# One pass for values and sums in the last attention, with three PSUM banks for S and two for T

## The chip, the cores and the metric

The kernel runs on one core of a Trainium2 chip. The metric is device time in microseconds (us) of one launch. Engines are named PE (TensorE: matmuls, and PEld its weight loads), DVE (VectorE), ACT (ScalarE), POOL (GpSimd) and SP, the queue that issues most DMA transfers.

## The reference

Sixteen sequences of 750 x 128 become 375 tokens of 512/256 features, pass two transformer layers with 8 heads of 32, then a third attention with 16 heads of 16, a causal mask and ALiBi slopes, and at last a layer that sends each token to one of eight experts:

```python
x = relu(x.reshape(B, 375, 256) @ W1.T + b1) @ W2.T + b2
for l in range(2):                       # layers 0 and 1: 8 heads of 32, no mask
    h = ln(x); q, k, v = heads(h @ Wq.T), heads(h @ Wk.T), heads(h @ Wv.T)
    x = x + softmax(q k^T / sqrt(32)) v @ Wo.T
    x = x + relu(ln(x) @ Fw1.T) @ Fw2.T
q, k, v = split(layernorm(x) @ w_in.T)   # last attention: 16 heads of 16
x = x + softmax(q k^T / 4 + alibi, causal) v @ w_out.T
s = layernorm(x); chosen = argmax(s @ gate_w.T)
x = x + s + expert_w[chosen] @ s
```

## The kernel before

All activations of a sequence are three tiles of 125 tokens (`NT = 3`, `TT = 125`, `T = 375`). The work is cut into steps (`"qk"`, `"S"`, `"T"`, `"pv"` and so on), which `network()` lists with a cost, the engine, what they need and which buffers they take and drop. `plan()` plays this network once on the host and writes down an order for each engine's queue (`ORDER`), the buffer of each step (`SLOT`) and who had it before (`BEFORE`); the kernel is then emitted in that order, each engine in its own queue, with semaphore waits where a step needs another. Among ready steps the most urgent goes first; the urgency of a step is the start of its sequence, which `PACE` sets (so many us between one sequence and the next), plus the length of the chain, less what remains behind the step. There are three passes over the sixteen sequences: pass 0 (input and layer 0), pass 1 (layer 1) and pass 2, `FIN` (last attention and experts). Several sequences are always in work at once. The steps of one attention group, four heads at a time (two groups per sequence in passes 0 and 1, four in FIN):

- `fill` (SP): queries and keys come by DMA from a DRAM scratch, where `spill` put them, into one of four `qk_st` buffers. In FIN the fills come in pairs, and each ends with a small transfer from `ali`.
- `S` (PE, L1084; in FIN also the mask by L1089): scores with queries on partitions, into a PSUM bank of kind S; `mx` (DVE, L1597) takes the row maxima and frees the bank. `nm` (PE, L1106) and `nr` (ACT, L1357) put the maxima as extra rows beside the queries.
- `T` (PE, L1119): scores again with keys on partitions, less the maxima, into a bank of kind T; `ex` (ACT, L1370) writes exp of it to `stage` and frees the bank. In FIN `cz` (POOL, L1849) clears what lies above the diagonal.
- `pv` (PE): for each of the three key tiles four matmuls of 32 output columns with the values as weights (L1149, bank `o`), and four with ones as weights (L1153, bank `d`), which give the softmax sums. In FIN a pair of groups goes into the same two banks: a head has 16 values, the weights hold the values of one group in 16 of 32 columns and zeros in the other 16 (the zeros are written by `vz` on POOL), and the matmuls of the second group add to the first. `ones_pv` has three forms for that.
- `sums` (ACT, L1381 and L1384): Ln and Exp(-x) of the sums; `nrm` (DVE, L1504): times that; `nh` and `nl` split the result in two fp32r parts (ACT L1308, POOL L1794); `wo` and all other large products are three fp32r matmuls each (L976).

PSUM has eight banks. `BANKS` caps each kind: S 2, T 3, o 1, d 1, all others (`g`) 3.

The first twelve sequences of FIN only keep their rows. When all twelve are kept, the tokens are sorted by expert (`cum`, `ix`), and 43 tiles of 128 tokens go through: `gx` (L1826) and `gw` (L1831) gather rows and weights, `put` (L1839) scatters the result, all three indirect DMAs in POOL's queue. Sequences 12 to 15 of FIN are worked on between these tiles and multiply with all experts directly (`moe`, twelve steps of six matmuls 125x512 each, added by DVE at L1638).

Of the kernel before, what the change touches and what calls it, by code (L numbers as in the profile page):

```python
# [16 lines left out]
T = S // 2  # L17
# [26 lines left out]
BANKS = {"S": 2, "T": 3, "o": 1, "d": 1, "g": 3}  # L44
# [16 lines left out]
V_B1, V_G1, V_H1, V_G2, V_H2, V_BQ, V_F1 = 0, 4, 8, 12, 16, 20, 28  # L61
# [50 lines left out]
PACE = {0: 10, 1: 10, FIN: 10}  # L112
# [8 lines left out]
def network():  # L121
# [33 lines left out]
    for p, s in itertools.product((0, 1, FIN), range(NB)):  # L155
# [64 lines left out]
        for g in range(G):  # L220
# [15 lines left out]
            first, final = (g % 2 == 0, g % 2 == 1) if fin else (True, True)  # L236
            p1 = None
            for kt in range(NT):
# [242 lines left out]
class Count:  # L481
# [5 lines left out]
    def add(self, key, n=1):  # L487
# [5 lines left out]
           "x_hi", "r_hi", "hi", "vf_done", "nm_row", "exp", "den", "ln_log", "ln_rstd", "sc_done", "w_split_hi",  # L493
           "r_done", "lo", "v_done", "x_done", "s_max", "ln_st", "ln_mv", "h_done", "gate", "hot", "w_split_lo",
           "sorted", "m_done",
           "lnb_ok", "bias_ok",
           "x_lo", "r_lo", "x_bias", "v_zero", "causal")


def tower_kernel(nc, xT, w, small, alibi, out):  # L500
    with ExitStack() as ctx:
# [40 lines left out]
        ones_pv = const[:, 7 * D + 36:7 * D + 132].rearrange("p (n k) -> p n k", n=3)  # L542
# [60 lines left out]
        for k in ORDER["act"]:  # L603
# [13 lines left out]
            if st == "ex":  # L617
                c["exp"].add(at)
            if st == "sums":
                c["den"].add((at, 0))  # L620
                c["den"].add((at, 1))
# [7 lines left out]
        for k in ORDER["dve"]:  # L629
# [43 lines left out]
        for k in ORDER["pool"]:  # L673
# [7 lines left out]
            if st == "vz":  # L681
                c["v_zero"].add(at, 2)
# [6 lines left out]
        for k in ORDER["sp"]:  # L689
# [17 lines left out]
        zeroed, zeroed_p, consts, ident_ok, vec_in, row_in, rank_in, ali_in = (sem(x) for x in (  # L707
            "zeroed", "zeroed_p", "consts", "ident_ok", "vec_in", "row_in", "rank_in", "ali_in"))
# [17 lines left out]
        def bank_read(*tag):  # L726
# [23 lines left out]
            if kind == "o":  # L750
                return "r_done", ("n", *was[1])
            if kind == "d":
                return "den", (was[1], 0)
# [1185 lines left out]
```

## Time and profile before

| | |
|---|---|
| median of 3 runs | 2234.58 us (2228.29 to 2238.73) |
| profiled execution: time, span | 2235.16 us, 2233.4 us |
| mean granted TensorE clock | 0.957 of 2.4 GHz |
| PE busy | 2068.2 us, 93% |
| DVE busy | 1472.1 us, 66% |
| ACT busy | 1197.6 us, 54% |
| POOL busy | 630.0 us, 28% |
| DMA engines, mean | q1 43.4%, 119 GB/s |

The span is the time between the first and the last instruction of the core; 1.8 us of the execution lie around it. The three passes follow one another: pass 0 up to about 700 us, pass 1 to about 1250, FIN after it; the sort is near 1920, and the tiles and the last sequences take the rest.

### The profile page before, as it was taken

Reading aid. Unit: us, or ns where it says so; the run is one execution under the profiler, and the core shown is the slowest. Engines: PE = TensorE matmul, PEld = TensorE weight load, DVE = VectorE, ACT = ScalarE, POOL = GpSimd, SP = SyncE. Lnnn points to the kernel's source line nnn. Section 1 sums busy time; section 2 is a strip of 40 time slices with the busy share of each in tenths; the row PEclk is TensorE's granted clock in tenths of the full one; section 3 lists DMA queues with packets and bytes.
Section 4 is the critical chain, followed back from the end, with each engine's and each line's share of the span. In section 5 each row is a group of like instructions: output and inputs, shape, how many; then the busy total and the mean of one; then the engine's idle time right before and its main releaser. Section 6 shows DMA issues by size and latency. Waiting matters only on the chain.

```text
span 2233.4 us, 41962 instructions
## 1 busy us (share of the span) xinstructions
PE 2068.2 (93%) x15894; PEld 1561.9 (70%) x15894; DVE 1472.1 (66%) x3511; ACT 1197.6 (54%) x2668; POOL 630.0 (28%) x649
## 2 busy tenths in 40 slices
PE   4899999999998999999999899999999999888777
PEld 4777777777776676666666677777777777666455
DVE  5667767767778477777776665656655665765456
ACT  2366565555554666565665565655666566332322
POOL 2312223223321121121111122222222222144666
PEclk9999999999999899999999999999999999898788
DMA  3553443344355427644545555555565555235342
GB/s 112 144 142 97 133 118 84 91 131 112 102 136 147 125 78 202 156 132 119 160 123 136 122 116 132 104 115 111 117 124 112 111 121 122 48 77 126 110 129 82
DMA packets 117280, 265.87 MB, mean 119 GB/s; under 512 B 19609, under 2 KB 79770, under 8 KB 117065
## 3 DMA queue, kind: packets, MB, share of 16 engines
q1 hardware_dynamic: 108137, 238.09, 43.4%
q0 software_dynamic: 8944, 25.11, 3.9%
q8 instruction: 127, 2.08, 0.4%
q14 instruction: 72, 0.59, 0.1%
HBM read 163.17 MB, written 103.42 MB: 119 GB/s over the span
## 4 chain that ended last, share of the span: by engine, by line
PE 71%; DMA 10%; DVE 7%; issue 4%; POOL 3%; ACT 3%; SPq 1%; POOLq 0%; DVEq 0%; ACTq 0%
PE ps L976 26%; PE ps L1119 11%; PE ps L1149 10%; PE ps L1084 9%; PE ps L1153 8%; DMA qk_st<-ali 3%; DVE const L1597 3%; DMA xres<-xkeep 2%; PE ps L1051 2%; PE ps L1089 2%; PE ps L1106 1%; SPq L905 1%; POOL stage L1831 1%; DMA out_dram<-stage,const 1%; ACT qk_st L1357 1%
## 5 line engine op out<-in xcount | busy, mean ns | idle before, releaser
L1597 DVE TENSOR_REDUCE const<-ps 125x1 f32<-125x375 f32 (+2 forms) x1216 | 644.6, 561 | 268.2 <-PE ps L1089 162.7
L1370 ACT ACTIVATE stage<-ps 125x375 f32<-125x375 f32 (+1 forms) x1216 | 543.6, 502 | 309.8 <-PE ps L1119 302.0
L1084 PE MATMUL ps<-qk_st 96*125 96x376 f32 (+2 forms) x1536 | 428.5, 346 | 27.7 <-DMA qk_st<-ali 13.7
L1119 PE MATMUL ps<-qk_st 100*125 100x376 f32 (+2 forms) x1536 | 408.0, 344 | 13.3 <-ACT qk_st L1357 5.9
L1084 PEld LDWEIGHTS ps<-qk_st 96*125 96x125 f32 x1536 | 261.7, 192 | 128.6 <-issue 65.2
L1119 PEld LDWEIGHTS ps<-qk_st 100*125 100x125 f32 x1536 | 254.5, 192 | 97.5 <-issue 46.5
L1149 PE MATMUL ps<-stage,vs 125*32 125x375 f32 (+2 forms) x3072 | 289.2, 449 | 13.2 <-POOL stage L1849 10.3
L1153 PE MATMUL ps<-stage,const 125*32 125x375 f32 (+2 forms) x3072 | 280.3, 437 | 0.0
L976 PE MATMUL ps<-a_hi,w_lo 128*128 128x376 f32 (+2 forms) x608 | 212.0, 349 | 33.6 <-DVE w_lo L1451 23.6
L1357 ACT CAST qk_st<-ps 4x750 fp32r<-4x750 f32 x256 | 189.5, 776 | 87.9 <-PE ps L1106 85.0
L1794 POOL TENSOR_TENSOR a_lo<-rt,a_hi 128x375 fp32r<-128x375 f32 x96 | 95.1, 990 | 465.9 <-ACT a_hi L1308 465.6
L1849 POOL TENSOR_SCALAR_AFFINE_SELECT stage<-stage 125x500 f32<-125x500 f32 x192 | 122.0, 640 | 347.6 <-ACT stage L1370 347.3
L976 PE MATMUL ps<-w_hi,a_lo 128*125 128x256 f32 (+1 forms) x672 | 210.6, 313 | 2.5 <-POOL a_lo L1794 2.0
L976 PE MATMUL ps<-a_lo,w_hi 128*128 128x376 f32 (+2 forms) x608 | 206.3, 339 | 0.0
L976 PE MATMUL ps<-a_hi,w_hi 128*128 128x376 f32 (+2 forms) x608 | 206.3, 339 | 0.0
L1810 POOL TENSOR_TENSOR xres<-xres,const 125x768 f32<-125x768 f32 x64 | 117.0, 1828 | 298.8 <-DVE hn L1555 298.8
L976 PE MATMUL ps<-w_hi,a_hi 128*125 128x256 f32 (+1 forms) x672 | 200.9, 299 | 0.0
L976 PE MATMUL ps<-w_lo,a_hi 128*125 128x256 f32 (+1 forms) x672 | 200.8, 299 | 0.0
L1153 PEld LDWEIGHTS ps<-stage,const 125*32 125x32 f32 x3072 | 101.1, 113 | 110.1 <-issue 100.0
L1794 POOL TENSOR_TENSOR b_lo<-rt,b_hi 128x375 fp32r<-128x375 f32 (+1 forms) x96 | 94.9, 992 | 208.5 <-ACT b_hi L1300 208.0
L1524 DVE TENSOR_TENSOR xres<-ps,xres 125x256 f32<-125x256 f32 x240 | 99.3, 417 | 77.2 <-PE ps L976 75.7
L976 PEld LDWEIGHTS ps<-a_hi,w_lo 128*128 128x128 f32 (+2 forms) x608 | 110.4, 182 | 50.1 <-issue 32.4
(135 smaller groups left out, 3371.9 us busy)
## 6 DMA issues: line engine op xcount, KB each, us to landing
qk_st<-scr SPq DMA_DIRECT2D x192, 376.0 KB
scr<-b_hi SPq DMA_DIRECT2D x192, 188.0 KB, 2.0
scr<-b_lo SPq DMA_DIRECT2D x192, 188.0 KB, 2.2
qk_st<-scr SPq DMA_DIRECT2D x192, 188.0 KB
xkeep<-xres SPq DMA_DIRECT2D x32, 384.0 KB
xres<-xkeep SPq DMA_DIRECT2D x32, 384.0 KB, 3.2
hn<-xT_dram SPq DMA_DIRECT2D x16, 375.0 KB, 5.4
keep<-hn SPq DMA_DIRECT2D x12, 360.0 KB
```

Of the source, the lines that this page charges most:

```text
L976: mm = pe.matmul(dst, st[a], mv_[b], start=k == 0, stop=k == n - 1)
L1084: mm = pe.matmul(bank(*k)[0:TT, cols * x:cols * (x + 1)], q_st[n][0:MROW, j + x, TT * i:TT * i + TT], k_st[n][0:MROW, j + x, 0:cols], star ...
L1119: mm = pe.matmul(bank(*k)[0:TT, (TP - q0) * x:(TP - q0) * (x + 1)], k_st[n][0:MROW + 4, j + x, TT * kt:TT * kt + TT], q_st[n][0:MROW + 4, ...
L1149: pe.matmul(bank("o", two)[32 * j:32 * j + 32, q0:T], vs[SLOT["V", J]][0:TT, col + 32 * j:col + 32 * j + 32], src[0:TT, j, q0:T], start=fi ...
L1153: mm = pe.matmul(bank("d", two)[32 * j:32 * j + 32, q0:T], ones_pv[0:TT, 1 + g % 2 if p == FIN else 0, :], src[0:TT, j, q0:T], start=first ...
L1357: act.copy(q_st[SLOT["qk", U]][r:r + 4, 2 * h:2 * h + 2, 0:T], bank("nm", U)[r:r + 4, None, 0:T].to_broadcast([4, 2, T])).then_inc(sems["n ...
L1370: act.activation(pt[SLOT["pt", (U, kt)]][0:TT, j:j + w, q0:T], src[:, :, q0 % 2:q0 % 2 + T - q0], ACT.Exp, scale=SCALE[p]).then_inc(sems[" ...
L1524: dve.tensor_tensor(xres[n][0:TT, i, :], bank(*tag)[0:TT, 0:D], xres[n][0:TT, i, :], ALU.add).then_inc(sems["x_done"], 1)
L1597: dve.tensor_reduce(nmx[n][0:TT, 4 * i + j:4 * i + j + w], bank("S", *at)[0:TT, 0:w * cols].rearrange("p (x n) -> p x n", x=w)[:, :, 0:n_] ...
L1794: pool.tensor_tensor(lo, rt[SLOT["rt", tag]][0:hi.shape[0], 0:T], hi.bitcast(F32), ALU.subtract).then_inc(sems["r_lo"], 1)
L1810: pool.tensor_tensor(xres[n][0:TT], xres[n][0:TT], row[r][0:TT, None, :].to_broadcast([TT, NT, D]), ALU.add).then_inc(sems["x_bias"], 1)
L1849: pool.affine_select(out=pd, in_=pd, compare_op=ALU.is_ge, fill=0.0, base=0, pattern=[[0, 4], [1, TT]], channel_multiplier=-1).then_inc(se ...
```

## The change

In FIN the 16 columns beside each head's values hold ones in place of zeros. The first group of a pair goes into bank `o`, the second into bank `d`, so that each of them holds values in one half of every 32 partitions and sums in the other half; the four matmuls with `ones_pv` are gone from FIN (passes 0 and 1 keep them). `keep` (ACT, new) copies bank `o` twice out of PSUM with a 0/1 scale per partition: sums half to `rden`, values half to `rt`. `join` (DVE, new) adds the other group's halves from bank `d` to both. `swap` (DVE, new) exchanges the halves of 16 partitions in `rden`; then `sums`, `nrm`, `nh`, `nl` as before, but `sums` and `nrm` now read SBUF only. Beside it, `BANKS` goes to S 3, T 2, g 4, and `PACE` from 10 to 15 in all passes, and the plan, which decides the order on all engines, is made anew.

```diff
-BANKS = {"S": 2, "T": 3, "o": 1, "d": 1, "g": 3}
+BANKS = {"S": 3, "T": 2, "o": 1, "d": 1, "g": 4}
-PACE = {0: 10, 1: 10, FIN: 10}
+PACE = {0: 15, 1: 15, FIN: 15}
...
-                pv = add(("pv", U, kt), "pe", n / 300 + .03, e + v, pv, mode="cols",
-                         take=[("bank", ("o", two)), ("bank", ("d", two))] if first and kt == 0 else [],
+                pv = add(("pv", U, kt), "pe", n / (600 if fin else 300) + .03, e + v, pv, mode="cols",
+                         take=[] if kt else [("bank", (x, two)) for x in ("od"[g % 2] if fin else "od")],
...
-                    for j in range(4):
-                        mm = pe.matmul(bank("d", two)[32 * j:32 * j + 32, q0:T],
-                                       ones_pv[0:TT, 1 + g % 2 if p == FIN else 0, :], src[0:TT, j, q0:T],
-                                       start=first and kt == 0, stop=final and kt == NT - 1)
+                        mm = pe.matmul(bank(into, two)[32 * j:32 * j + 32, q0:T],
+                                       vs[SLOT["V", J]][0:TT, col + 32 * j:col + 32 * j + 32], src[0:TT, j, q0:T],
+                                       start=kt == 0, stop=kt == NT - 1)
+                    if p != FIN:
+                        for j in range(4):
+                            mm = pe.matmul(bank("d", two)[32 * j:32 * j + 32, 0:T], ones_pv[0:TT, 0:32], src[0:TT, j, 0:T],
+                                           start=kt == 0, stop=kt == NT - 1)
...
+                if kind == "keep":
...
+                    act.activation(rden[SLOT["rd", at]][:], bank("o", at)[:, 0:T], ACT.Copy, scale=second_half
+                                   ).then_inc(sems["kept"], 1)
...
+                    act.activation(rt[SLOT["rt", ("n", J, x)]][:, 0:T], bank("o", at)[:, 0:T], ACT.Copy, scale=first_half
+                                   ).then_inc(sems["kept"], 1)
...
+                if kind == "join":
...
+                    for to, half in ((rden[SLOT["rd", at]][:], first_half), (rt[SLOT["rt", ("n", J, x)]][:, 0:T], second_half)):
+                        dve.scalar_tensor_tensor(out=to, in0=bank("d", at)[:, 0:T], scalar=half, in1=to, op0=ALU.mult,
+                                                 op1=ALU.add).then_inc(sems["joined"], 1)
+                if kind == "swap":
...
+                    dve.stream_shuffle(t, t, [(y + 16) % 32 for y in range(32)]).then_inc(sems["joined"], 1)
...
-                        pool.memset(v_view(J)[:, :, r, :, 1 - r, :], 0.0).then_inc(sems["v_zero"], 1)
+                        pool.memset(v_view(J)[:, :, r, :, 1 - r, :], 1.0).then_inc(sems["v_one"], 1)
```

First place: PE's queue of before where pass 0 ends and pass 1 begins. `qk_st 125x376` at L1084 is one S step; what follows "waits" is what it waits for (s_max: that DVE has read the bank; st_in: a fill).

```order
L1084 MATMUL ps<-qk_st 125x376 [waits s_max,st_in2]
L1084 MATMUL ps<-qk_st 125x376 [waits s_max] x3
L1084 MATMUL ps<-qk_st 125x376 [waits x_done]
L1084 MATMUL ps<-qk_st 125x376 [waits s_max] x2
L1051 MATMUL ps<-unit_r,hn 128x125 [waits h_done,x_done]
L1051 MATMUL ps<-unit_r,hn 128x125 x2
L1084 MATMUL ps<-qk_st 125x376 [waits s_max] x2
L1051 MATMUL ps<-unit_r,hn 128x125 [waits s_max]
L1051 MATMUL ps<-unit_r,hn 128x125 x2
L1084 MATMUL ps<-qk_st 125x376 [waits s_max] x3
```

These rows are part of 35 S steps in a row with no T step among them. The changed kernel has at the same point, where the last sequence of pass 0 and the first of pass 1 are in work, S (L1099 there) and T (L1134 there) in turn:

```order
L1099 MATMUL ps<-qk_st 125x376 [waits v_done,st_in1]
L1099 MATMUL ps<-qk_st 125x376 [waits s_max] x2
L1134 MATMUL ps<-qk_st 125x376 [waits x_done]
L1121 MATMUL ps<-unit_r,const 100x125 [waits x_done]
L1121 MATMUL ps<-unit_r,const 100x125 x2
L1099 MATMUL ps<-qk_st 125x376 [waits s_max]
L1134 MATMUL ps<-qk_st 125x376 [waits exp]
L1134 MATMUL ps<-qk_st 125x376 [waits s_max]
L1165 MATMUL ps<-stage,vs 32x375 x4
L1170 MATMUL ps<-stage,const 32x375 x4
```

Apart from the start of the program, the longest stretch of S steps without a T step is 35 before and 16 in the changed kernel.

Second place: the end of POOL's queue, before. L1839 is a scatter of a tile, L1826 and L1831 are its gathers, L1803 adds the normed rows of sequence 15 to its residual, which stands before its expert products.

```order
L1803 TENSOR_TENSOR xres2<-xres2,hn1 125x768
L1826 DMA stage1<-keep,const 128x512
L1831 DMA stage1<-exp_rows_dram,const 128x512
L1839 DMA out_dram<-stage2,const 4500x256
L1839 DMA out_dram<-stage3,const 4500x256
L1839 DMA out_dram<-stage0,const 4500x256
L1826 DMA stage2<-keep,const 128x512
```

In the changed kernel (L1886 scatter, L1896 the mask of the last attention, L1841 `nl`, L1850 the same addition) the queue ends so:

```order
L1896 AFFINE_SELECT stage2<-stage2 125x4x125
L1886 DMA out_dram<-stage1,const 4500x256
L1896 AFFINE_SELECT stage0<-stage0 125x4x125
L1896 AFFINE_SELECT stage2<-stage2 125x4x125
L1886 DMA out_dram<-stage3,const 4500x256
L1841 TENSOR_TENSOR a_lo2<-rt1,a_hi2 128x375
L1850 TENSOR_TENSOR xres2<-xres2,hn2 125x768
```

All tiles now stand ahead of the last attention group's end; before, eighteen rows with tiles followed L1803 of sequence 15. In PE's queue the rows behind the last `pv` step fall from 198 to 108.

Third place: DVE's queue in FIN. Before, `nrm` is one row, which waits for PE and ACT:

```order
L1504 TENSOR_TENSOR rt<-ps,rden 128x375 [waits r_lo,o_full,den]
```

In the changed kernel a pair of groups has four (L1546 `join`, L1552 `swap`, L1536 `nrm`), with row maxima (L1644) between:

```order
L1546 SCALAR_TENSOR_TENSOR rden<-ps,vec,rden 128x375 [waits o_full,kept]
L1546 SCALAR_TENSOR_TENSOR rt<-ps,vec,rt 128x375
L1644 TENSOR_REDUCE const<-ps 125x2 [waits s_full]
L1610 TENSOR_TENSOR a_lo<-ps,a_hi 128x375 [waits hi]
L1644 TENSOR_REDUCE const<-ps 125x1 [waits s_full] x2
L1552 STREAM_SHUFFLE rden<-rden 128x375 [waits joined]
```

## Rows read from the trace of the kernel before

**Rows 1.** Busy time by stretch: start:end, width, each engine, PEclk, DMA, GB/s

```profile
0.00:100.00 100.00, 63.73 (x375) 62.03 (x376) 62.30 (x153) 26.09 (x50) 31.73 (x33) 0.95 0.39 119
200.00:700.00 500.00, 495.16 (x3610) 373.89 (x3609) 357.80 (x851) 284.33 (x639) 143.35 (x117) 1.00 0.42 113
700.00:1400.00 700.00, 663.89 (x4856) 476.35 (x4854) 484.28 (x1175) 412.42 (x939) 135.78 (x126) 0.96 0.52 133
1400.00:1900.00 500.00, 487.52 (x4622) 376.39 (x4620) 298.95 (x709) 306.64 (x683) 135.35 (x191) 1.00 0.55 115
1920.00:2233.00 313.00, 241.66 (x1515) 185.65 (x1515) 180.56 (x412) 94.19 (x198) 163.90 (x165) 0.82 0.36 96
```

**Rows 2.** The chain that ended last, all of it: two pieces, one sequence apart

```profile
1604.17 5.24 DMA qk_st<-ali
1648.53 5.41 DMA qk_st<-ali
```

**Rows 3.** The chain from 1555 to 1604 us: pieces of three `pv` steps

```profile
1573.18 0.77 PE ps L1149 x8
1573.95 0.63 PE ps L1153 x8
...
1577.68 0.56 PE ps L1149 x8
1578.24 0.42 PE ps L1153 x8
...
1580.59 0.35 PE ps L1149 x8
1580.94 0.21 PE ps L1153 x8
```

**Rows 4.** The sums' matmuls by the line L1153, 1290 to 1920 and then to the end

```profile
L1153 PE MATMUL ps<-stage,const x1320: 270/374/833, 1294.7 to 1918.0; 125*32 125x375 f32 x63, 125*32 125x250 f32 x63, 125*32 125x125 f32 x63
L1153 PE MATMUL ps<-stage,const x216: 270/415/833, 1946.2 to 2174.3; 125*32 125x375 f32 x36, 125*32 125x250 f32 x36, 125*32 125x125 f32 x36
```

**Rows 5.** Groups by line and form, 1500 to 1700 us, mean ns after the comma

```profile
L1370 ACT ACTIVATE stage<-ps 125x375 f32<-125x375 f32 x68 | 28.5, 481 | 3.1 <-PE ps L1119 2.6
L1327 ACT CAST a_hi<-ps 128x375 fp32r<-128x375 f32 x18 | 8.1, 476 | 8.5 <-PE ps L1051 8.5
L1504 DVE TENSOR_TENSOR rt<-ps,rden 128x375 f32<-128x375 f32 x9 | 4.9, 542 | 1.5 <-ACT rden L1384 1.5
```

**Rows 6.** Busy time in three stretches where pass 0 ends

```profile
700.00:720.00 20.00, 16.02 (x97) 13.85 (x94) 18.50 (x45) 5.61 (x12) 1.42 (x2) 0.96 0.51 149
720.00:740.00 20.00, 17.00 (x91) 13.99 (x91) 13.44 (x33) 10.87 (x23) 5.61 (x4) 0.70 0.30 104
740.00:760.00 20.00, 17.36 (x112) 8.64 (x112) 2.72 (x6) 9.43 (x23) 0.98 (x1) 0.74 0.66 155
```

**Rows 7.** The chain from 695 to 765 us: start, us, what

```profile
710.38 6.62 DMA qk_st<-scr
...
719.63 0.91 DVE const L1597 x2
...
722.33 1.00 DVE const L1597 x2
...
747.74 6.52 DMA qk_st<-scr
```

**Rows 8.** POOL by line, from 1940 to 2174.1, then to the end

```profile
L1826 POOL DMA_INDIRECT stage<-keep,const x32 | 33.6, 1050 | 37.5 <-PE ps L1153 19.8 <-DMA out_dram<-stage,const 11.8 <-issue 5.9
L1831 POOL DMA_INDIRECT stage<-exp_rows_dram,const x32 | 33.2, 1037 | 13.2 <-issue 12.3 <-DVE stage L1759 0.6 <-ACT stage L1370 0.3
L1839 POOL DMA_INDIRECT out_dram<-stage,const x31 | 31.6, 1019 | 35.5 <-DVE stage L1759 21.7 <-issue 8.4 <-DMA out_dram<-stage,const 5.4
...
L1839 POOL DMA_INDIRECT out_dram<-stage,const x13 | 13.7, 1057 | 8.1 <-DVE stage L1759 5.2 <-issue 3.0
L1831 POOL DMA_INDIRECT stage<-exp_rows_dram,const x11 | 11.5, 1043 | 3.8 <-issue 3.5 <-DMA out_dram<-stage,const 0.3
L1826 POOL DMA_INDIRECT stage<-keep,const x11 | 11.4, 1037 | 5.2 <-issue 2.6 <-DMA out_dram<-stage,const 2.3 <-PE ps L1153 0.3
```

**Rows 9.** DVE and POOL in order of time from 2170 us: start, us

```profile
2207.22 2.11 DVE L1638 SCALAR_TENSOR_TENSOR xres<-ps,hot,xres 125x256 f32<-125x256 f32 x4
...
2229.20 0.98 POOL L1839 DMA_INDIRECT out_dram<-stage,const  x1 [3.03 <-DVE stage L1759]
```

**Rows 10.** The chain near 2024 us: sixty matmuls of 512 columns

```profile
2024.19 12.55 PE ps L976 x60
```

More of the change, by code:

```diff
@@ L541, in tower_kernel @@
         idx, widx = (row[R_B2][:, at:at + ST].bitcast(U32) for at in (0, 64))
-        ones_pv = const[:, 7 * D + 36:7 * D + 132].rearrange("p (n k) -> p n k", n=3)
+        ones_pv = const[:, 7 * D + 36:7 * D + 132]
+        first_half, second_half = (vec[:, V_HALF + x:V_HALF + x + 1] for x in range(2))
         unit_r, mask_r = sb("unit_r", [128, 128], F32R), sb("mask_r", [128, 2, TT + 1], F32R)
@@ L618, in tower_kernel @@
                 c["exp"].add(at)
+            if st == "keep":
+                c["kept"].add(at, 2)
             if st == "sums":
@@ L649, in tower_kernel @@
                 c["s_max"].add(at)
+            if st == "join":
+                c["joined"].add((at, 0))
+                c["joined"].add((at, 1))
+            if st == "swap":
+                c["joined"].add((at, 2))
             if st == "bs":
@@ L750, in bank_read @@
             if kind == "o":
-                return "r_done", ("n", *was[1])
+                return ("kept", was[1]) if was[1][0][0] == FIN else ("r_done", ("n", *was[1]))
             if kind == "d":
-                return "den", (was[1], 0)
+                return ("joined", (was[1], 1)) if was[1][0][0] == FIN else ("den", (was[1], 0))
             if kind == "score":
@@ L1133, in _ @@
                                 pe.wait_ge(*due)
-                    two = (J, g // 2) if p == FIN else U
-                    first, final = (g % 2 == 0, g % 2 == 1) if p == FIN else (True, True)
+                    two, into = ((J, g // 2), "od"[g % 2]) if p == FIN else (U, "o")
                     q0 = TT * kt if p == FIN else 0
@@ L1141, in _ @@
                                 pe.wait_ge(*due)
-                        if first:
-                            if due := new(*bank_read("o", two)):
-                                pe.wait_ge(*due)
+                        if due := new(*bank_read(into, two)):
+                            pe.wait_ge(*due)
+                        if p != FIN:
                             if due := new(*bank_read("d", two)):
@@ L1346, in _ @@
                         act.wait_ge(*due)
-                    if due := new("v_zero", (J,)):
+                    if due := new("v_one", (J,)):
                         act.wait_ge(*due)
@@ L1375, in _ @@
                     n = SLOT["rd", (J, x)]
-                    if due := new("o_full", ((J, 2 * x + 1 if J[0] == FIN else x), NT - 1)):
-                        act.wait_ge(*due)
-                    if BEFORE["rd", (J, x)] is not None:
-                        if due := new("r_done", ("n", *BEFORE["rd", (J, x)])):
+                    if J[0] == FIN:
+                        if due := new("joined", (at, 2)):
                             act.wait_ge(*due)
-                    act.activation(rden[n][:], bank("d", two)[:, 0:T], ACT.Ln).then_inc(sems["den"], 1)
+                    else:
+                        if due := new("o_full", ((J, x), NT - 1)):
+                            act.wait_ge(*due)
+                        if BEFORE["rd", (J, x)] is not None:
+                            if due := new("r_done", ("n", *BEFORE["rd", (J, x)])):
+                                act.wait_ge(*due)
+                    act.activation(rden[n][:], rden[n][:] if J[0] == FIN else bank("d", two)[:, 0:T], ACT.Ln
+                                   ).then_inc(sems["den"], 1)
                     if due := new("den", (at, 0)):
```

71 lines of the change are left out of this document (45 added, 26 removed).

## The prediction

> **What bounds the kernel now.** I read the busy times by stretch first [rows 1]. From 200 to 700 us (pass 0) PE is busy for 495.2 of 500 us at the full 2.4 GHz; no other engine is above 72%. From 1400 to 1900 (FIN, the last attention) it is busy for 487.5 of 500 us, with DVE at 60% and ACT at 61%. So in these stretches the time is the sum of PE's columns, and a matmul that goes away gives its own time back. Two stretches are different. From 700 to 1400 PE is idle for 36.1 us, and the mean granted clock is 0.96: 0.04 x 700 = 28 us more are lost to the lower of its two levels, 1.2 GHz. That makes 64 us that better cover could win back. From 1920 on PE is busy for 241.7 of 313 us at 0.82; there tiles and the last sequences wait for one another, and a matmul less is worth less than its time.
>
> Next the chain that ended last. It comes back to the small fill from `ali` once per sequence, at 1604.17 and 1648.53 [rows 2]: one sequence of FIN takes 44.4 us. Inside it the chain shows what each `pv` step costs: values 0.77, 0.56 and 0.35 us for the three key tiles, sums behind them 0.63, 0.42 and 0.21 us [rows 3].
>
> **What is removed.** FIN has 16 sequences x 4 groups x 3 key tiles = 192 pieces of sums; the records agree, 1320 + 216 = 1536, eight to a piece [rows 4]. By the chain a group's three pieces take 0.63 + 0.42 + 0.21 = 1.26 us, and 64 groups 80.6 us. I take the pieces of the chain, since the busy time of a row counts the overlap of neighbours again. Of the 192 pieces 165 (69 us) lie ahead of 1920, where PE is the bound, and 27 (11 us) in the tail.
>
> The pieces are not halves of a pair: the values cost 0.14 us more than the sums for each width [rows 3], and that is paid once, on entering the form with 32 output columns. The Trainium skill (TensorEngine Tiling (Array Packing), Key Properties) says that a change of tiling mode drains TensorE. The trace agrees with 0.14 us; whoever halved 0.77 + 0.63, 0.56 + 0.42 and 0.35 + 0.21 would get 1.47 us a group and 94 us in all, and with the switch left in place it is 80.6.
>
> **What is added.** Per pair of groups, 32 pairs: `keep` is two ACT copies of 128x375 from PSUM, nearest row 476 ns [rows 5], 0.95 us; `join` two DVE operations with one PSUM input, nearest row `nrm` at 542 ns, 1.08 us; `swap` one DVE pass over 128x375 in SBUF. No shuffle is in this trace: its bounds are nothing and two such DVE passes, 1.08 us; I take the one row it is nearest to, the same width on the same engine, 0.55. That is 1.9 us of ACT and 3.3 us of DVE per sequence. Both lie off PE's path: per sequence of 44.4 us DVE has 26.5 us of work and ACT 27.2 (their shares in [rows 1]). Without the sums a sequence takes 44.4 - 5.0 = 39.4 us; DVE then has 29.8 of them and ACT 29.1. If that cover were gone, 32 x 1.63 = 52 us of DVE would lie open. What is late next is the pair's result: from the last `pv` to Ln it now passes join and swap and the row maxima queued between them on DVE (three or four of about 0.5 us [rows 7]), about 4 us in all. Who waits for it is `nh`, `nl`, `wo`; two or three other sequences are in work then, so it costs nothing until the last pair of the program. There the queue is empty, and it costs 0.54 x 2 + 0.55 + hops, 2 us.
>
> **What is moved.** The third bank for S, the second for T and PACE give a new order on all engines. Where pass 0 ends, PE's queue of before has 35 S steps with no T step among them. Each S needs DVE's maxima of the one two before it, and two maxima take 0.91 to 1.00 us in the chain, while PE starves: 3.98, 3.00 and 2.64 us of idle in three stretches of 20 us, at clocks of 0.96, 0.70 and 0.74 [rows 6, 7]. Idle and lost clock together are 9.6 + 0.8 + 6.0 + 5.2 = 22 us in these 60. The chain has two fills of 6.6 us in it there [rows 7]. In the new order S and T alternate at this point, with three banks for S, and work of the older pass is left to cover the fills. Pass 1 lost the other 42 us in short gaps of the same kind. Bounds: nothing of the 64 us comes back, or all of it. The trace shows S waiting for DVE where it loses time, which is what the third bank is for, but fills and waits on latency stay; I take half, 32 us.
>
> Against it stands T with two banks: T may run only two ahead of exp. A piece of exp takes 481 ns [rows 5]. In a run of four T steps with nothing between, the third would wait one exp more than with three banks; there are 192 such runs in passes 0 and 1 and as many part runs in FIN. At worst 384 x 0.48 = 184 us. The new order has hardly any run of T longer than two, so I cost it at nothing; PE has S, L976 and `pv` to put between.
>
> **The tail.** Before, 59 us lie between the last piece of sums (2174.3) and the end (2233.4), and 35 of the 129 indirect DMAs of the tiles with them [rows 4, 8]. In the new order the tiles stand ahead of the last group's end, and the last sequence goes alone: 33 us of latency from its last `pv` to its first expert sum (2174.3 to 2207.2 [rows 9]), less up to 8 for the tile work that stood between; 72 matmuls of 512 columns at 12.55 / 60 = 0.209 us, 15 us [rows 10]; 4 us from 2229.2 to the end [rows 9]; the 2 us above. That is 46 to 54 us, 5 to 13 less than 59. But the 35 DMAs go ahead of it: 36.6 us busy and 9 us of issue [rows 8], 46 us. From 1940 to 2174 POOL was busy for 124 of 234 us, so they fit, if PE keeps its slots moving. Bounds -13 and +41; I take -9 and 18 of the 46 uncovered, so +9. What the 11 us of sums give back here is in the 80.6 and is the first part that could fail.
>
> **The sum.** 2235.2 (the profiled execution, 0.6 above the median of the runs) - 80.6 - 32 + 9 = 2131.6, so 2132 us.
>
> **Rivals.**
> Only the columns go: the plan's order is no better at the passes' edges. For it: gaps by latency (the fills of 6.6 us) need no bank. 2235.2 - 80.6 + 9 = 2164.
> All of it goes: 64 us come back and the tail closes up: 2235.2 - 80.6 - 64 - 13 = 2078. For it: 22 of the 64 us sit at one place that the order visibly mends.
> FIN gets another bound, so that the change does not do what it says: the sequence cannot fall to 39.4 us, since the fill from `ali` is in the chain once per sequence at 5.2 to 5.4 us [rows 2], and DVE works nearly 30 of 39.4 us in bursts. If half of the 69 us ahead of 1920 is lost to it: 2132 + 35 = 2167, with no recovery at the edges 2199. The Trainium skill (TensorEngine Tiling (Array Packing), PSUM Bottleneck) warns that packing speeds up TensorE but not the evacuation of PSUM, which is this case; DVE at 60% before speaks against it.
> Slower: T with two banks. If 70% of the worst 184 us comes true, PE stands in front of exp in all passes: 2132 + 129 = 2261. It decides the sign from 56% on (103 of 184). Against it: ACT was busy for 57 to 61% only, and T rarely stands in runs.
>
> **How the numbers follow.** Forecast 0.45, columns only 0.25, all of it 0.14, another bound in FIN 0.11, slower by T 0.05. The time is the likeliest case's, 2132 us, its own range 2110 to 2155. The whole range goes from 2082 to 2188: the low end holds most of the full recovery, the high end the columns with an open tail (2235.2 - 80.6 + 41 = 2196, less a little) and most of the other bound. A measurement of this kernel tells about 0.5%, 11 us, from no change. All cases but the last are faster than 2223 us; some of the last two lie within 0.5%: faster 0.93, same 0.03, slower 0.04.
>
> **What would show it.** Right: no sums row in FIN, 1536 records fewer; the sequence's period in the chain near 39.4 us; the first `pv` piece still at 0.77; `swap` near 0.55 and `join` near 0.54 us; PE idle between 700 and about 1400 below 36 us and the clock above 0.96; about 50 us from the last `pv` to the end with hardly a tile in it. Wrong: waits of PE for exp in passes 0 and 1; PE below 97% in FIN with DVE or a fill named as releaser; a tail that is longer than 313 us by more than 20.

## The result

| | median | runs |
|---|---|---|
| before | 2235.51 us | 4, 2228.29 to 2238.73 |
| changed | 2084.8 us | 4, 2080.22 to 2092.03 |
| ratio | 0.9333 | 95% interval 0.9294 to 0.9372 |

The profiled execution took 2080.2 us, its span 2078.5 us, 155 us less than before. 2132 us had been forecast, with a range of 2082 to 2188: the sign was clear, the time lies 3 us inside the low end, and the gain is half as large again as the 103 us of the sum. Two executions of the experiments below, one of e1 at 2701.2 us and one of e3 at 6135.6 us, fell in a slow state and are left out of the medians.

**Busy time by stretch** of the changed kernel, columns as in [rows 1]:

```profile
200.00:700.00 500.00, 498.79 (x3741) 392.41 (x3740) 365.32 (x899) 300.24 (x665) 141.19 (x114) 1.00 0.43 118
700.00:1400.00 700.00, 683.73 (x5320) 512.75 (x5320) 542.31 (x1323) 473.55 (x1072) 163.39 (x164) 1.00 0.59 147
1300.00:1700.00 400.00, 399.90 (x3329) 324.25 (x3328) 315.47 (x768) 308.42 (x683) 125.71 (x178) 1.00 0.64 137
1735.00:2078.00 343.00, 261.86 (x1465) 202.05 (x1465) 197.29 (x460) 114.74 (x244) 169.35 (x172) 0.78 0.38 95
```

Compare the first row with its partner in [rows 1]. PE's busy time went from 495 to 499 us of 500, which looks like nothing. Its matmuls went from 3610 to 3741, and the busy time of the weight loads (the second engine in the row) from 374 to 392 us. The window of 500 us does not hold quite the same work in both kernels, so here are two sequences in the middle of pass 0, before and then in the changed kernel:

```profile
481.69:565.39 83.70, 82.73 (x597) 62.18 (x595) 58.47 (x138) 46.34 (x104) 24.40 (x20) 1.00 0.42 112
447.34:525.63 78.29, 78.29 (x595) 63.09 (x595) 56.36 (x139) 46.73 (x104) 24.56 (x20) 1.00 0.44 119
```

The counts of matmul records differ by two, yet the matmuls were "busy" for 82.7 us before and for 78.3 after. So PE had stood in front of something before that its busy time does not show.

**The chain** shows it, here the summary of its pieces over the same two sequences, before (481.7 to 565.4 us):

```profile
by line: PE ps L976 48.2%; PE ps L1149 11.0%; PE ps L1084 10.0%; PE ps L1153 9.0%; PE ps L1119 8.2%; ACT stage L1370 4.8%; ACT qk_st L1357 3.5%; PE ps L1106 1.9%; DVE const L1597 1.3%; ACT a_hi L1327 1.0%; PE ps L1051 0.8%; issue 0.4%
```

and in the changed kernel (447.3 to 525.6 us):

```profile
by line: PE ps L991 49.7%; PE ps L1099 13.0%; PE ps L1134 11.8%; PE ps L1165 11.1%; PE ps L1170 9.7%; PE ps L1066 3.3%; PE ps L1121 1.6%
```

Before, 11% of the chain are ACT (exp and the rows of maxima), DVE and issue; now there is nothing but PE. The two sequences took 83.7 us before and 78.3 after.

**One sequence of the last attention.** A sequence's normed rows leave in `keep<-hn` once its attention is done. Its first and its twelfth time, in the queue of SP, before:

```profile
1384.95 0.75 SPq L947 DMA_DIRECT2D keep<-hn  x2
...
1877.92 0.72 SPq L947 DMA_DIRECT2D keep<-hn  x2
```

and in the changed kernel:

```profile
1287.08 0.73 SPq L962 DMA_DIRECT2D keep<-hn  x2
...
1704.30 0.72 SPq L962 DMA_DIRECT2D keep<-hn  x2
```

493.0 us for eleven sequences were 44.8 each; 417.2 us are 37.9. The chain of FIN (1450 to 1650 us) has PE alone in it; the fill from `ali`, which [rows 2] show once per sequence, is gone:

```profile
by line: PE ps L991 26.9%; PE ps L1099 20.2%; PE ps L1134 18.6%; PE ps L1165 16.1%; PE ps L1104 8.3%; PE ps L1066 3.9%; PE ps L1121 3.7%; PE ps L1218 2.2%; issue 0.0%
```

**The new operations**, groups by line and form from 1450 to 1650 us (after the bar busy us, mean ns):

```profile
L1399 ACT ACTIVATE rt<-ps,vec 128x375 f32<-128x375 f32 x11 | 6.4, 579 | 0.1
L1395 ACT ACTIVATE rden<-ps,vec 128x375 f32<-128x375 f32 x11 | 6.4, 579 | 0.0
L1546 DVE SCALAR_TENSOR_TENSOR rden<-ps,vec,rden 128x375 f32<-128x375 f32 x11 | 6.5, 595 | 0.0
L1552 DVE STREAM_SHUFFLE rden<-rden 128x375 f32<-128x375 f32 x11 | 6.3, 573 | 0.0
```

**The sort**, which opens the tail, before and then in the changed kernel (duration min/median/max in ns, first and last start in us):

```profile
L1221 PE MATMUL ps<-stage x2: 406/457/508, 1921.0 to 1921.3; 125*125 125x288 f32 x2
```

```profile
L1237 PE MATMUL ps<-stage x2: 406/442/478, 1735.2 to 1735.5; 125*125 125x288 f32 x2
```

With the spans that makes a tail of 312 us before and 343 us now. The account of the 155 us by these marks: 98 us are won up to the first sequence that leaves FIN, 76 in the eleven after it, 12 on to the sort, and 31 are lost in the tail. A mark tells when a sequence was done and not how much work was: what an order gains by finishing older sequences first, it may leave for the tail.

### The profile page after: what moved, and what is told of

It reads as the page before. It is cut to its first block, busy times and chain, and to the rows that moved or that the text cites. A ratio compares the mean times of both kernels' runs of the same rounds, so it can differ in the third digit from the quotient of the medians.

```text
span 2078.5 us, 39108 instructions
## 1 busy us (share of the span) xinstructions
PE 1937.3 (93%) x14358; PEld 1509.8 (73%) x14358; DVE 1502.7 (72%) x3636; ACT 1233.7 (59%) x2732; POOL 635.9 (31%) x649
## 4 chain that ended last, share of the span: by engine, by line
PE 79%; DVE 6%; DMA 5%; POOL 4%; issue 4%; ACT 2%; SPq 0%; POOLq 0%; DVEq 0%; ACTq 0%
PE ps L991 31%; PE ps L1134 12%; PE ps L1099 11%; PE ps L1165 11%; PE ps L1170 5%; PE ps L1066 3%; PE ps L1104 2%; PE ps L1121 2%; DMA out_dram<-stage,const 2%; POOL stage L1878 1%; DMA xkeep<-xres 1%; DVE const L1644 1%; POOL stage L1873 1%; POOL out_dram L1886 1%; DVE hn L1602 1%
## 5 line engine op out<-in xcount | busy, mean ns | idle before, releaser
L1644 DVE TENSOR_REDUCE const<-ps 125x1 f32<-125x375 f32 (+2 forms) x1216 | 631.4, 560 | 169.7 <-PE ps L1099 95.8
L1386 ACT ACTIVATE stage<-ps 125x375 f32<-125x375 f32 (+1 forms) x1216 | 561.8, 499 | 278.9 <-PE ps L1134 267.3
L1134 PE MATMUL ps<-qk_st 100*125 100x376 f32 (+2 forms) x1536 | 416.7, 342 | 9.9 <-ACT stage L1386 5.0
L1099 PE MATMUL ps<-qk_st 96*125 96x376 f32 (+2 forms) x1536 | 401.7, 339 | 14.9 <-issue 7.3
L1134 PEld LDWEIGHTS ps<-qk_st 100*125 100x125 f32 x1536 | 257.5, 193 | 103.8 <-issue 67.2
L1099 PEld LDWEIGHTS ps<-qk_st 96*125 96x125 f32 x1536 | 259.9, 191 | 73.9 <-issue 46.6
L991 PE MATMUL ps<-a_hi,w_lo 128*128 128x376 f32 (+1 forms) x608 | 213.6, 351 | 26.3 <-DVE w_lo L1481 24.0
L1841 POOL TENSOR_TENSOR a_lo<-rt,a_hi 128x375 fp32r<-128x375 f32 x96 | 96.1, 1001 | 364.5 <-ACT a_hi L1324 364.4
L991 PE MATMUL ps<-a_lo,w_hi 128*128 128x376 f32 (+1 forms) x608 | 205.3, 338 | 0.0
L991 PE MATMUL ps<-a_hi,w_hi 128*128 128x376 f32 (+1 forms) x608 | 205.1, 337 | 0.0
L1896 POOL TENSOR_SCALAR_AFFINE_SELECT stage<-stage 125x500 f32<-125x500 f32 x192 | 124.9, 652 | 250.9 <-ACT stage L1386 250.5
L1841 POOL TENSOR_TENSOR b_lo<-rt,b_hi 128x375 fp32r<-128x375 f32 (+1 forms) x96 | 96.2, 1003 | 247.1 <-ACT b_hi L1316 247.0
L1170 PE MATMUL ps<-stage,const 125*32 125x375 f32 x1536 | 156.4, 478 | 0.0
L1165 PEld LDWEIGHTS ps<-stage,vs 125*32 125x32 f32 x3072 | 68.3, 110 | 104.4 <-issue 54.4
L991 PEld LDWEIGHTS ps<-a_hi,w_lo 128*128 128x128 f32 (+1 forms) x608 | 109.9, 181 | 46.0 <-issue 26.6
L991 PEld LDWEIGHTS ps<-w_hi,a_lo 128*125 128x125 f32 x672 | 126.9, 189 | 21.4 <-POOL a_lo L1841 6.1
```

Of the source, the lines that this page charges most:

```text
L991: mm = pe.matmul(dst, st[a], mv_[b], start=k == 0, stop=k == n - 1)
L1099: mm = pe.matmul(bank(*k)[0:TT, cols * x:cols * (x + 1)], q_st[n][0:MROW, j + x, TT * i:TT * i + TT], k_st[n][0:MROW, j + x, 0:cols], star ...
L1134: mm = pe.matmul(bank(*k)[0:TT, (TP - q0) * x:(TP - q0) * (x + 1)], k_st[n][0:MROW + 4, j + x, TT * kt:TT * kt + TT], q_st[n][0:MROW + 4, ...
L1165: mm = pe.matmul(bank(into, two)[32 * j:32 * j + 32, q0:T], vs[SLOT["V", J]][0:TT, col + 32 * j:col + 32 * j + 32], src[0:TT, j, q0:T], st ...
L1170: mm = pe.matmul(bank("d", two)[32 * j:32 * j + 32, 0:T], ones_pv[0:TT, 0:32], src[0:TT, j, 0:T], start=kt == 0, stop=kt == NT - 1)
L1386: act.activation(pt[SLOT["pt", (U, kt)]][0:TT, j:j + w, q0:T], src[:, :, q0 % 2:q0 % 2 + T - q0], ACT.Exp, scale=SCALE[p]).then_inc(sems[" ...
```

## The experiments

For each run two marks are read from its trace in the way shown above: the time per sequence in FIN, over eleven sequences, and the tail, from the sort to the end of the span. Each ratio is against executions of the kernel before that were taken with that run (medians of 2233.0 to 2236.2 us), so differences taken from the column of medians are good to about 3 us. In every run that changes a number of the plan or a step's cost, the order on all engines is made anew.

| kernel | median us | ratio to before (95%) | FIN, us a sequence | tail, us |
|---|---|---|---|---|
| before | 2235.5 | | 44.8 | 312 |
| changed | 2084.8 | 0.9333 (0.9294 to 0.9372) | 37.9 | 343 |
| e1, columns only | 2248.9 | 1.0061 (1.0034 to 1.0087) | 48.0 | 309 |
| e2, order only | 2181.8 | 0.9768 (0.9746 to 0.9789) | 43.0 | 379 |
| e3, changed, old banks | 2068.7 | 0.926 (0.9234 to 0.9286) | 37.6 | 317 |
| e4, changed, old PACE | 2215.4 | 0.9912 (0.9886 to 0.9938) | 44.6 | 309 |
| e5, before, half the sums | 2213.4 | 0.9899 (0.9877 to 0.992) | 43.1 | 316 |
| e8, e1 with thin fills | 2203.5 | 0.984 (0.9812 to 0.9868) | 44.0 | 315 |
| e9, e1, PACE 15 in FIN | 2104.7 | 0.9397 (0.9369 to 0.9425) | 37.7 | 310 |
| e11, before, PACE 15 in FIN | 2242.7 | 1.0043 (1.0024 to 1.0062) | 43.5 | 364 |
| e6, swap three times | 2098.5 | 0.9381 (0.9362 to 0.9399) | 38.6 | 352 |
| e7, tiles paced | 2043.2 | 0.9156 (0.9124 to 0.9187) | 37.9 | 300 |
| e10, e7 with S 2, T 2 | 2017.9 | 0.9047 (0.9012 to 0.9082) | 37.1 | 305 |
| e12, S 2, T 3, tiles paced | 2033.8 | 0.9119 (0.9089 to 0.9149) | 36.9 | 293 |

### Which part does it: e1 to e4

e1, the new computation with the old numbers of the plan:

```diff
-BANKS = {"S": 3, "T": 2, "o": 1, "d": 1, "g": 4}
+BANKS = {"S": 2, "T": 3, "o": 1, "d": 1, "g": 3}
-PACE = {0: 15, 1: 15, FIN: 15}
+PACE = {0: 10, 1: 10, FIN: 10}
```

> The changed kernel with the old numbers for the plan: S 2, T 3, g 3 and PACE 10. Theory A (the 70 us beyond the removed columns come from the order: waits of PE inside all three passes that the busy time hides): the removed sums give their 81 us less some tail, so 2155 to 2175 us, pass 0 and 1 keep their old periods of 41.9 and 34 us a sequence, FIN goes from 44.4 to about 39.4. Theory B (a removed column gives back more than its own time, since PE is then less in front of DVE and ACT): 2100 to 2125 us with FIN near 38.

It was 14 us slower than before by the ratio, which is under 1% but outside the interval of no change. Neither theory had it: FIN had lost its sums and yet went from 44.8 to 48.0 us a sequence. The stretch from 1450 to 1700 us says how, first the busy times, then the chain:

```profile
1450.00:1700.00 250.00, 221.36 (x1646) 179.97 (x1645) 160.95 (x393) 151.13 (x338) 62.64 (x89) 0.90 0.50 105
```

```profile
1487.88 7.70 DMA qk_st<-ali
1539.02 7.02 DMA qk_st<-ali
...
1589.80 6.82 DMA qk_st<-ali
1677.56 7.15 DMA qk_st<-ali
```

PE is idle for 29 of 250 us, the clock is at 0.90, and the fill that took 5.2 to 5.4 us of the chain per sequence [rows 2] now takes 7. Its share of the chain is no greater for that, 11.5% in e1 against 12.8% before from 1450 to 1700 us. What PE waited for in this stretch (us in total, times, longest), the three largest:

```profile
PE ps L1099 <- DMA qk_st<-ali: 7.7, 5, 2.8
PE ps L991 <- POOL a_lo L1841: 6.3, 5, 2.3
PE ps L1121 <- DVE const L1644: 6.3, 5, 1.9
```

So PE waits for fills, but as much for `nl` (POOL), which ends the longer way of a pair's result, and for the row maxima on DVE. In the kernel before, PE waited 3.9 us for the fill in these 250 us and not at all for `nl`.

e2, the kernel before with the new numbers:

```diff
-BANKS = {"S": 2, "T": 3, "o": 1, "d": 1, "g": 3}
+BANKS = {"S": 3, "T": 2, "o": 1, "d": 1, "g": 4}
-PACE = {0: 10, 1: 10, FIN: 10}
+PACE = {0: 15, 1: 15, FIN: 15}
```

> The kernel before with the new numbers for the plan alone: S 3, T 2, g 4, PACE 15; the sums are still computed by their own matmuls. Theory A: 2150 to 2175 us, with 39.2 us a sequence in pass 0 and 31.2 in pass 1 as in the changed kernel, FIN near 43. Theory B: 2200 us or more, periods of pass 0 and 1 as before.

54 us faster (theory A's 2150 to 2175 was missed by 7 us, its periods hold): passes 0 and 1 run as in the changed kernel, and FIN takes 43.0 us a sequence. From here to the changed kernel the computation changes and the numbers of the plan stay, in orders that keep PE fed: 42.97 - 37.93 = 5.0 us a sequence, which is the price of the prediction to the tenth (4 x 1.26). In all it is 97 us, 16 more than the 80.6 of the price: e2's tail is 35 us longer than the changed kernel's, though it has only 260 matmuls more in it (1725 and 1465), some 14 us by the pieces of the chain. The two steps alone give +14 and -54, both together -151.

e3 and e4 undo one half of the numbers each, e3 the banks, e4 PACE:

```diff
-BANKS = {"S": 3, "T": 2, "o": 1, "d": 1, "g": 4}
+BANKS = {"S": 2, "T": 3, "o": 1, "d": 1, "g": 3}
```

> The changed kernel with the old banks (S 2, T 3, g 3) and the new PACE 15. Theory A1 (the third bank for S is what takes the waits away in pass 0 and 1): near e1, 2140 to 2170 us, pass 0 back at about 41.9 us a sequence. Theory A2 (PACE does it, since work of an older sequence is put between): within 15 us of the changed kernel, 2085 to 2100, pass 0 near 39.2.

```diff
-PACE = {0: 15, 1: 15, FIN: 15}
+PACE = {0: 10, 1: 10, FIN: 10}
```

> The changed kernel with the new banks and the old PACE 10. Theory A1 (banks): within 15 us of the changed kernel, 2085 to 2100 us. Theory A2 (pace): 2140 to 2170 us, pass 0 at about 41.9 us a sequence.

PACE does it. Without it (e4) 131 of the 151 us are gone, more than the expectation had, which was 2140 to 2170 us. Without the banks (e3) the kernel is 16 us faster than the changed one. With the new numbers of banks together (S 3, T 2, g 4) passes 0 and 1 are shorter (the first sequence leaves FIN at 1287.1 us, in e3 at 1310.2), but the tail is 26 us longer. It is not the third bank for S that shortens them: e10 below has S 2 with T 2 and g 4, and its first sequence leaves at 1274.6. The banks are no gain in this kernel.

### Do columns give their own time: e5

e5 is the kernel before without the sums of the second group of each pair in FIN:

```diff
-                    for j in range(4):
+                    for j in range(4) if first else ():
                         mm = pe.matmul(bank("d", two)[32 * j:32 * j + 32, q0:T],
-                                       ones_pv[0:TT, 1 + g % 2 if p == FIN else 0, :], src[0:TT, j, q0:T],
-                                       start=first and kt == 0, stop=final and kt == NT - 1)
+                                       ones_pv[0:TT, 0, :], src[0:TT, j, q0:T],
+                                       start=kt == 0, stop=kt == NT - 1)
```

> The kernel before with its plan, slots and queues untouched, but the sums' matmuls of the second group of each pair in the last attention are left out (the first group's are kept, with ones in all 32 columns, so the second group's heads are divided by the first group's sums). 96 pieces of 192 go, 40.3 us by the chain. Theory A (a removed column gives its own time where the order stays): 2235 - 40 = 2195, down to 2205 if the tail's part is lost. Theory C (the last attention is held by the fills, one of which stands in the chain per sequence, so columns give little): 2215 to 2232, the period of a sequence near 43.5 us and PE idle in it.

22 us for 40.3 us of columns, and 1.7 us a sequence where 2.5 had gone. It lies at the edge between the two theories: in the old order, which this run keeps step for step, a bit more than half of a removed column comes back. PE's idle time from 1450 to 1700 us rises from 5.8 to 8.3 us, most of it in front of fills.

### What the old order waits for: e8 and e9

e8 has the order of e1, step for step, and PE's work too, but leaves out the third transfer of each fill in FIN behind the first ones, so that the low part of the keys is that of an older group:

```diff
-                    for r, (q, k_) in enumerate(((0, 2), (1, 2), (0, 3))):
+                    for r, (q, k_) in enumerate(((0, 2), (1, 2), (0, 3))[:3 if p != FIN or first_fin(U) else 2]):
```

> e1_columns_only with the third transfer of each fill of the last attention left out (the low part of the keys stays that of an older group; one transfer of 188 KB in three less, and its issue). PE's matmuls are the same. Theory C (with PACE 10 the last attention waits for fills): 20 to 50 us faster than e1, 2200 to 2230, the period below 47 us. Rival D (it waits for the longer chain keep, join, swap and for DVE): within 8 us of e1, 2242 to 2258.

45 us faster than e1, 44.0 us a sequence, and the share of the `ali` fill in the chain fell from 11.5% to 2.3% (both from 1450 to 1700 us, e1 first, then e8):

```profile
by line: PE ps L991 19.3%; DMA qk_st<-ali 11.5%; PE ps L1134 10.6%; PE ps L1099 9.9%; PE ps L1165 8.5%; DVE const L1644 5.1%; PE ps L1104 4.1%; issue 3.1%; PE ps L1121 2.7%; DMA xres<-xkeep 2.4%; SPq L920 2.3%; PE ps L1066 2.2%; ACT qk_st L
```

```profile
by line: PE ps L991 22.4%; PE ps L1134 15.5%; PE ps L1165 13.8%; PE ps L1099 11.4%; DVE const L1644 5.6%; PE ps L1104 4.6%; PE ps L1066 2.8%; PE ps L1121 2.6%; issue 2.6%; DMA qk_st<-ali 2.3%; POOL a_lo L1841 2.0%; PE ps L1218 1.8%; ACT qk_
```

So the fills are worth 4.0 us a sequence. PE's waits for `nl` (6.3 us in this stretch) and for row maxima (5.6) are left, and 44.0 is still far from 37.9.

e9 gives e1 the new PACE in the last pass alone:

```diff
-PACE = {0: 10, 1: 10, FIN: 10}
+PACE = {0: 10, 1: 10, FIN: 15}
```

> e1_columns_only with PACE 15 in the last pass alone. If what PACE gives there is within the last pass: near 40 us a sequence in it, passes 0 and 1 as before (41.9 and 34), 2150 to 2175 us. If it needs the earlier passes to hand over in another order: 2220 us or more.

2104.7 us: one number is worth 144 us over e1, and PE is without a gap:

```profile
1450.00:1700.00 250.00, 250.00 (x2106) 202.91 (x2106) 200.22 (x481) 193.19 (x434) 79.33 (x115) 1.00 0.63 136
```

It was faster than expected, by 45 us against the near end. Why one number does this can be read in PE's order. Between a sequence's first S step and the first S step of its third group stand 109 to 135 steps in the kernel before and 101 to 131 in e1 (sequences 2 to 13), but 45 in the changed kernel, 44 in e2 and 48 or 49 in e9. With PACE 10 a younger sequence's first two groups go ahead of the older one's last two.

What that does to a fill can be counted in the same queue. In each of these plans the third group's fill takes its `qk_st` buffer over from the third group of the sequence before it, whose last T step frees it. Between that T step and the first S step that reads the new contents PE has 15 steps in the kernel before and 14 to 18 in e1, but 33 in the changed kernel, 41 in e2 and 42 in e9 (sequences 3 to 11). With few steps between, the fill of 5 to 7 us is not done when PE comes to it. e8 shows this part, 45 of the 144 us; that the rest is the waits for `nl` and DVE is read from e1's trace and not shown by a run.

### Is it PACE by itself: e11

The same number in the kernel before:

```diff
-PACE = {0: 10, 1: 10, FIN: 10}
+PACE = {0: 10, 1: 10, FIN: 15}
```

> The kernel before with PACE 15 in the last pass alone, nothing else changed; the sums keep their matmuls. If PACE keeps PE fed in the last attention by itself: a period near 43 us (44.8 before), as in e2_order_only, and 2190 to 2215 us; e9 against it then gives the columns' worth where PE is fed, 80 us or more. If the order pays only with the columns gone: 2228 to 2240.

FIN fell to 43.5 us a sequence as expected and its order has 40 steps at the place named above, but the median rose by 10 us (ratio 1.0043): the tail took 364 us in place of 312. What was won before the sort was given back behind it. e9 against e11 is the new computation where PE is fed: 138 us, of which 43.5 - 37.7 = 5.8 us a sequence in FIN, and 54 us in the tail, which the plan laid out otherwise.

### DVE's cover: e6

```diff
-                    dve.stream_shuffle(t, t, [(y + 16) % 32 for y in range(32)]).then_inc(sems["joined"], 1)
+                    for r in range(3):
+                        dve.stream_shuffle(t, t, [(y + 16) % 32 for y in range(32)]).then_inc(sems["joined"], 1)
+                        if r < 2:
+                            dve.wait_ge(sems["joined"], c["joined"].after[(at, 2)] - 2 + r)
```

> The changed kernel with each swap done three times (same result), each waiting for the one before: 64 more DVE passes of about 0.57 us, 36 us of DVE, and 1.3 us more on each pair's way. If DVE's additions are covered, as the prediction had it: 2085 to 2092 us. If DVE in bursts bounds the last attention: 2100 to 2120 us.

13.7 us for 36 us of DVE, 0.65 us a sequence in FIN, between the two cases. DVE's cover, which the prediction counted as full, is nearly used up at 37.9 us a sequence: DVE is busy for 79% there, in bursts of row maxima.

### The tail, and a version that beats both: e7, e10, e12

e7 changes the plan of the changed kernel so that tiles come later: it counts each indirect DMA as dearer and has a tile due every 4 us in place of every 1 us.

```diff
-        add(("gx", t), "pool", 1.1, [("idx", 0)], ("gx", t - 1) if t else None, lag=3.0, take=[("pt", ("tile", t))])
-        add(("gw", t), "pool", 1.1, [("idx", 0)], ("gx", t), lag=3.0)
+        add(("gx", t), "pool", 1.35, [("idx", 0)], ("gx", t - 1) if t else None, lag=3.0, take=[("pt", ("tile", t))])
+        add(("gw", t), "pool", 1.35, [("idx", 0)], ("gx", t), lag=3.0)
-        add(("put", t), "pool", 1.1, [("mr", t)], lag=3.0, drop=[("pt", ("tile", t))])
+        add(("put", t), "pool", 1.35, [("mr", t)], lag=3.0, drop=[("pt", ("tile", t))])
-        begin["moe", t] = begin[FIN, 10] + t
+        begin["moe", t] = begin[FIN, 10] + 4 * t
```

> The changed kernel with two numbers of the plan mended for the tail: each indirect DMA counted at 1.35 us of POOL in place of 1.1 (1.03 us busy and 0.31 of issue in the trace), and a tile due every 4 us in place of every 1 us, so that the last sequences' attention stands ahead of late tiles. If the tail of 343 us is long because tiles push the last sequences back to the end: 2055 to 2072 us, the end from the last pv filled with tiles again. If it is bound by PE's work at a low clock whatever the order: 2080 to 2090.

The tail fell from 343 to 300 us and the time to 2043 us, 42 less than the changed kernel and 12 below the expectation. Part of it is in what PE's `pv` steps wait for: their masks stand in POOL's queue among the tiles' DMAs. From the sort to the end, changed kernel first, then e7:

```profile
PE ps L1165 <- POOL stage L1896: 22.3, 13, 3.7
...
PE ps L1165 <- POOL stage L1896: 8.0, 7, 1.8
```

Its wait for gathered rows falls from 26.9 to 12.4 us, while the one for the tiles' low parts (DVE, L1800) rises from 5.2 to 19.5. PE's busy time falls from 261.9 to 243.4 us for the same count of matmuls, as the mean granted clock of the tail rises from 0.78 to 0.84. The place of the tiles goes with the length of the tail in all fourteen kernels. Where the last scatter starts 50 us or more behind the last `pv` matmul, as before (2229.2 and 2174.3 us) and in e7 (2038.3 and 1974.5), the tail is 293 to 317 us. Where it starts within 4 us of it or earlier, which is so in the changed kernel, e2, e6 and e11, the tail is 343 to 379 us.

e10 takes a bank from S as well:

```diff
-BANKS = {"S": 3, "T": 2, "o": 1, "d": 1, "g": 4}
+BANKS = {"S": 2, "T": 2, "o": 1, "d": 1, "g": 4}
```

> As e7_tiles_paced, with two banks for S as well (S 2, T 2, g 4): the third bank for S goes to no kind of its own. If the third bank for S is needed in steady work: slower than e7 by 10 us or more, pass 0 above 40 us a sequence. If not (e3 was faster than the changed kernel with S 2): within 8 us of e7.

2017.9 us, the fastest of all fourteen, 0.9047 of before. The expectation had it level with e7; it is 25 us faster, since FIN takes 37.1 us a sequence and the sort comes 30 us earlier. e12 has the old S 2 and T 3 with g 4, and other numbers of pace; its indirect DMAs count 1.35 as in e7, which the cut diff leaves out:

```diff
-BANKS = {"S": 3, "T": 2, "o": 1, "d": 1, "g": 4}
+BANKS = {"S": 2, "T": 3, "o": 1, "d": 1, "g": 4}
-PACE = {0: 15, 1: 15, FIN: 15}
+PACE = {0: 16, 1: 16, FIN: 15}
...
-        begin["moe", t] = begin[FIN, 10] + t
+        begin["moe", t] = begin[FIN, 10] + 5 * t
```

> The changed computation with the old banks but g 4 (S 2, T 3), PACE 16 in passes 0 and 1 and 15 in the last, indirect DMAs at 1.35 us and a tile due every 5 us. Tries for the best of both: if old banks cost nothing and the tail is shortened as in e7, 2045 to 2065 us; if the two gains exclude each other, near 2070 as e3.

2033.8 us, with the shortest tail of all, 293 us. Both cases of the expectation lay higher (2045 to 2065 us, or near 2070).

## Why the prediction was right, and where it was wrong

**The columns: right in price in FIN, too low in all.** 80.6 us were put down for them, 5.0 us a sequence. e2 against the changed kernel gives 5.0 us a sequence and 97 us in all, e11 against e9 gives 5.8 and 138; what lies above the price is mostly in the tail. The warning drawn from the Trainium skill (TensorEngine Tiling (Array Packing), Key Properties) held too: the first piece of `pv` still takes 0.77 us with the sums gone, here in the chain from 1500 to 1540 us of the changed kernel. The pieces of 16 in one row are two `pv` steps behind one another, and enter the form once:

```profile
1504.89 0.77 PE ps L1165 x8
...
1508.10 0.56 PE ps L1165 x8
...
1509.51 0.98 PE ps L1165 x16
```

But the step took for granted that PE is fed. Alone, with the old numbers of the plan, the new computation made the kernel slower (e1).

**What is moved: mis-sized, and this is the step that failed.** The sum had -32 us for the new order, and with the +9 of the tail -23. e2, which has the new order and the old computation, measures -54 in all. Its marks say where: -121 up to the sort (the first sequence leaves FIN at 1291.4 in place of 1385.0 us, eleven sequences take 472.7 in place of 493.0, and the way on to the sort 35.7 in place of 43.1) and +66 in the tail. Not all of the 121 is time won, since 1725 matmuls lie behind the sort in e2 and 1515 before. Counted by the work done, from the start, before and then e2:

```profile
0.00:1400.00 1400.00, 1319.16 (x9567) 983.73 (x9568) 977.23 (x2345) 787.07 (x1768) 327.07 (x288) 0.97 0.48 126
0.00:1320.00 1320.00, 1263.12 (x9563) 972.90 (x9567) 964.38 (x2349) 791.03 (x1763) 331.47 (x290) 0.99 0.50 132
```

e2 is 80 us ahead after the same count of matmuls, and had been 14 ahead where before stood at 700 us. By the busy time of the weight loads it is 67 us ahead, and had been 26. Both counts are rough, as the orders mix the steps differently. They give 41 to 66 us between 700 and 1400, where the sum had half of 64, and 14 to 26 ahead of it, where the sum had nothing. The sum took pass 0 for full, since PE was busy for 495 of 500 us. It was not: pass 0 goes from 41.9 to 39.1 us a sequence. The Trainium skill (Trainium Kernel Development and Optimization, Reading a trace) calls matmul busy time a bad metric for how close a kernel is to what the chip can do, and names the busy share of the weight loads as a good one. The traces agree: over the two sequences shown above the weight loads were busy for 74% of the time before and for 81% in the changed kernel, where the matmuls' share went from 99% to 100%. The prediction wrote that no other engine was above 72% there; the weight loads stood at 75%, and the chain inside pass 0, which had 11% of ACT, DVE and issue in it, had been there to read.

The reason given was wrong as well. The prediction gave the recovery to the third bank for S. e3 has the old banks and is faster than the changed kernel, and e10 with two banks for S is faster than e7 with three. It is PACE.

**What is added: right, but sized low.** `keep` takes 579 ns a copy against 476 put down, `join` 595 against 542, `swap` 573 against 550. All lie off PE's path in the changed kernel, but e6 shows the cover to be thin: 36 us more of DVE cost 14 us. That nobody waits for the longer way of a pair's result holds in the changed kernel's FIN; in e1 PE waited 6.3 us of 250 for its end, `nl`.

**The tail: right in sign, too small.** +9 us were put down between -13 and +41; it is +31. The end has the shape that was foreseen: from the last `pv` piece (2035.2) to 2078.5 us lie 43 us with one scatter in them, 3 us less than the near end of the 46 to 54. The 72 matmuls of the last sequence's experts stand alone at the end, 15 us put down:

```profile
2055.42 18.25 PE ps L991 x72
```

So the cost lies ahead of the end, with the tiles moved ahead, as the sum's 18 us said, and it is more than those: PE is busy for 261.9 us there in place of 241.7, with 50 matmuls fewer but at a granted clock of 0.78 in place of 0.82. e7, which puts tiles later, takes all of it back. [rows 8] add up to 130 indirect DMAs for the kernel's 129, so 34 lie behind the last sums and not 35, which changes nothing.

**The rivals.** "All of it goes" at 2078 us is 2 us from the profiled execution, but by luck in its terms: the order gave more than its 64 us up to the sort, and the tail did not close up by 13 but grew by 31. The forecast itself missed two terms to the same side, and its range holds the time by 3 us only. "FIN gets another bound" with the fill as the bound was given 0.11 for this change; it is what happens in e1, which has the old PACE. T with two banks costs nothing that shows: from 200 to 700 us PE waits 0.3 us for exp in the changed kernel, and e10, also with two, is the fastest.

Open is what the banks alone are worth: in e3, e10 and e12 each change of them also gave a new order of all else, and the differences of 16 to 25 us are those of whole plans. Open too is how the 151 us divide: -97 for the computation holds with the new numbers of the plan, +14 with the old ones.

## What to carry to other kernels

Price removed matmuls by the chain's pieces, and then ask who feeds the engine: where it was fed they gave 5.0 and 5.8 us a sequence for a price of 5.0, where it was not they gave a bit more than half of it or less than nothing. A matmul row that is 99% busy need not be full, as pass 0 shows; compare matmuls per time or the weight loads, and read how much of the chain inside the stretch belongs to other engines. Where a host plan sets the order, a change of work needs the plan tuned with it: the two halves of this change gave +14 and -54 us alone, and -151 together. And where a gain in one stage is set by the order, read the tail too: e11 won 1.3 us a sequence in FIN and lost 51 us in the tail.

## What the runs showed of the hardware

A copy on ACT from PSUM with a scale per partition takes 579 ns for 128x375, where the plain cast takes 476 [rows 5]. A shuffle on DVE of 128x375 fp32 costs hardly more than an elementwise pass of that width: 573 ns beside 536 ns for `nrm` with both inputs in SBUF; the load of its mask took 9 ns.
